# Two layer norms of a pipelined mixing stage move from VectorE to ScalarE

### What is the reference?

```python
h = concat([patches @ conv_w + conv_b + pos, txt], axis=1)     # 64 x 48 x 192
# mixer (L0_attn), on x = layernorm(h)
k, v, sr = ln1(x) @ Wk.T, ln1(x) @ Wv.T, sigmoid(ln1(x) @ Wr.T)   # first norm
y = bi_wkv(decay / T, first / T, k, v)        # running maximum, two scans, both directions
x = x + (sr * y) @ Wo.T
u = layernorm(x) * ln2_w + ln2_b              # second norm
x = x + sigmoid(u @ Wr_f.T) * (square(relu(u @ Wk_f.T)) @ Wv_f.T)
h = h + x
# feed-forward (L0_ffn)
h = h + gelu(layernorm(h) @ W0.T + b0) @ W1.T + b1                # third norm
# then: quantized attention with a batch norm, and a mixture of experts (top 2 of 8)
```

### What does the change do?

`apply` was one VectorE operation for each tile, (x - mean) * rstd. For the second norm of groups 0 to 6 and the third norm of groups 0 to 5, VectorE now forms only -mean * rstd for the three tiles in one small operation, and ScalarE forms rstd * x + shift, one operation for each tile. The groups behind the loop keep the old form. In ScalarE's order the third norm stands between the copies of keys and of values, the second norm between the exponentials and the gelus. VectorE's shift of the third norm stands ahead of the key scan; the application stood behind it.

```diff
-        nm = sb("nm", [P, 1, NT])
+        nm = sb("nm", [P, 3, NT])
...
+                def middle_norms(g):
+                    act.wait_ge(s["nm2"], g + 1)
+                    if g:
+                        act.wait_ge(s["turned3"], g)
+                    for j in range(3):
+                        t = g * 3 + j
+                        act.activation(hx[:, j, :], x1[:, j, :], ACT.Identity, scale=rs[:, MIXED, t:t + 1],
+                                       bias=nm[:, MIXED, t:t + 1]).then_inc(s["norm2"], 1)
+
+                def forward_norms(g):
+                    act.wait_ge(s["nm3"], g + 1)
+                    act.wait_ge(s["turned2"], g + 1)
+                    for j in range(3):
+                        t = g * 3 + j
+                        act.activation(hx[:, j, :], H[:, t, :], ACT.Identity, scale=rs[:, FFN, t:t + 1],
+                                       bias=nm[:, FFN, t:t + 1]).then_inc(s["norm3"], 1)
...
                     keys(i + 1)
+                    if 1 <= i:
+                        forward_norms(i - 1)
                     values(i + 1)
...
                         weights(i + 1)
                         shares(i + 1)
+                    if 0 <= i:
+                        middle_norms(i)
                     if 1 <= i:
                         gelus(i - 1)
...
+                def shifts(n, g, rstd, ready):
+
+                    r = three(g)
+                    v.wait_ge(s[rstd], g + 1)
+                    v.scalar_tensor_tensor(nm[:, n, r], mean[:, n, r, 0], -1.0, rs[:, n, r], ALU.mult, ALU.mult
+                                           ).then_inc(s[ready], 1)
...
                         v.tensor_tensor(x2b[:, :, :], H[:, three(g - 1), :], bcast(bpr[:, :], 3, 1), ALU.add
                                         ).then_inc(s["x2b"], 1)
-                        v.wait_ge(s["turned3"], EARLY if g == END else g)
-                    apply(MIXED, g, x1, "rstd2", "norm2")
+                    if g < END:
+                        shifts(MIXED, g, "rstd2", "nm2")
+                    else:
+                        v.wait_ge(s["turned3"], EARLY)
+                        apply(MIXED, g, x1, "rstd2", "norm2")
...
                     if 1 <= i:
                         finish(i - 1)
+                        shifts(FFN, i - 1, "rstd3", "nm3")
                     prefixes(i + 1)
-                    if 1 <= i:
-                        finished(i - 1)
                     maxima(i + 1)
```

### Where does the old version spend its time?

The page is one execution under the profiler, slowest core; times in us unless marked ns, Lnnn a source line. Parts: engine busy times, 40 slices in busy tenths (PEclk is TensorE's granted clock), DMA queues, the critical chain, the costliest instruction groups (busy, mean ns, idle before and its releaser), DMA issues. The chain is left out here.

```text
span 964.8 us, 14474 instructions
## 1 busy us (share of the span) xinstructions
PE 735.3 (76%) x5189; PEld 572.9 (59%) x5190; DVE 659.0 (68%) x1182; ACT 459.2 (48%) x767; POOL 270.4 (28%) x224
## 2 busy tenths in 40 slices
PE   4949999999999999999646208620491699999990
PEld 3426677767768577776435107410391599999980
DVE  6899989998988993245585999788819522222225
ACT  3424555556565634344597948772530122222223
POOL 2313324150513230000001830000200366666650
PEclk8558999999999999999855555555555699999995
DMA  7200000000000000000000000000380011111117
GB/s 215 53 25 1 25 1 25 1 25 1 25 1 1 1 1 1 0 1 1 1 1 2 1 0 2 1 1 0 85 283 0 25 60 61 60 62 61 54 39 294
DMA packets 17428, 36.13 MB, mean 37 GB/s; under 512 B 4831, under 2 KB 11751, under 8 KB 17248
## 3 DMA queue, kind: packets, MB, share of 16 engines
q1 hardware_dynamic: 12096, 25.31, 8.4%
q0 software_dynamic: 5280, 10.14, 3.5%
HBM read 25.99 MB, written 10.13 MB: 37 GB/s over the span
## 5 line engine op out<-in xcount | busy, mean ns | idle before, releaser
L2221 ACT ACTIVATE xT<-PS 128x256 f32<-128x256 f32 x55 | 21.1, 383 | 155.9 <-PE PS L2167 155.9
L2194 PE MATMUL PS<-W,hT 128*128 x440 | 80.6, 327 | 0.0
L2270 DVE COPY yb<-PS 128x192 f32<-128x192 f32 x55 | 19.7, 357 | 88.6 <-PE PS L2194 88.6
L2150 POOL DMA_INDIRECT y_rows<-yb,rows_to x55 | 64.4, 1171 | 51.2 <-DVE yb L2270 36.1
L399 POOL TENSOR_TENSOR rs<-vp,neghalf 128x3 f32<-128x3 f32 x16 | 19.5, 1216 | 205.0 <-DVE vp L883 198.1
L2194 PEld LDWEIGHTS PS<-W,hT 128*128 128x128 f32 x440 | 70.2, 190 | 0.1
L572 PE MATMUL PS<-hT,wkf 96*128 96x384 f32 x192 | 65.9, 501 | 1.3 <-ACT hT L764 1.3
L1234 POOL TENSOR_TENSOR LA<-LA,rm 112x1152 f32<-112x1152 f32 x16 | 33.8, 2119 | 115.0 <-DVE rm L1461 115.0
L2144 POOL DMA_INDIRECT xb<-x_rows,rows_from x55 | 53.9, 981 | 40.8 <-POOLq L1821 24.4
L541 PE MATMUL PS<-xf,w 96*128 96x384 f32 x192 | 63.9, 489 | 0.0
L2180 PE MATMUL PS<-xT,Wb 128*128 128x128 f32 x440 | 59.9, 280 | 0.0
(11 more groups left out here) (353 smaller groups left out, 1806.3 us busy)
## 6 DMA issues: line engine op xcount, KB each, us to landing
yk<-y_rows SPq DMA_DIRECT2D x8, 576.0 KB, 7.4
W<-in_w SPq DMA_DIRECT2D x1, 3072.0 KB, 20.4
LA<-in_patches SPq DMA_DIRECT2D x7, 384.0 KB, 3.2
x_rows<-X SPq DMA_DIRECT2D x4, 576.0 KB, 18.8
out_dram<-H SPq DMA_DIRECT2D x4, 576.0 KB, 4.0
hc<-in_text SPq DMA_DIRECT2D x8, 192.0 KB, 2.4
W<-in_w SPq DMA_DIRECT2D x2, 768.0 KB, 9.4
W<-in_w SPq DMA_DIRECT2D x2, 512.0 KB, 13.7
```

Of the source, the lines that this page charges most:

```text
L2150: gp.indirect_dma_start(Y_rows, bass.IndirectOffsetOnAxis(blocks["to"][:, b:b + 1], 0), yb[:, b % 2, :], None, bounds_check=2 * B * T - 1, ...
L2194: mm = pe.matmul(PS[:, 6 + par, 0:C], hT[:, par, m * P:(m + 1) * P], W2[:, bass.ds(e * 4 + m, 1), :].rearrange("p a n -> p (a n)"), start= ...
```

### How fast was the old version?

| | before |
|---|---|
| median of three runs | 966.12 us |
| profiled execution | 966.58 us, span 964.8 us |
| busy over the span: TensorE / VectorE / ScalarE / GpSimd | 76% / 68% / 48% / 28% |
| the loop over groups | from about 20 us to about 363 us |
| one step of it | about 43.4 us |

### Faster or slower?

Slower: a run takes 2.2% more time than it did.

The changed kernel takes 986.35 us (median of four runs, 984.76 to 987.86), the kernel before beside it 966.04 us. The ratio is 1.0217, 95% interval 1.0191 to 1.0243: 20.3 us slower. The profiled execution has a span of 982.9 us.

The account below looks back on a forecast made before the run. TensorE was taken to bound the kernel. Six steps with gelus at +3 to +4 us, against -1.2 to -3 us in the first three steps, gave a net of about +1.5 us: 967.6 us, range 961.5 to 972.5.

Parts of the forecast that it names:

- VectorE's shift of the second norm: Second norm on VectorE: a shift of about 0.2 us follows the inverse root at 287.55.
- what bounds the loop: Loop step of 43 us: TensorE, busy 42.96 us, bounds it; work taken off VectorE shows only where TensorE waits for it.
- norm, table load and gelus in a row: ScalarE, six steps with gelus: the norm now precedes table load and gelus, 0.5 to 0.7 us longer each, +3 to +4 us.
- The 0.66 us: TensorE's wait ahead of the second norm's transposes in one loop step, their input ready at 290.47.
- the first step's gain: First step, without gelus: TensorE waits 11.0 us for the second norm, and about 1.2 us of it goes.
- The 1 us each that the next two steps might give back: The two steps after the first, TensorE waiting 1.6 us each: up to 1 us back each as VectorE is relieved.
- the third norm is neutral: Third norm, last step: its shift's wait for GpSimd's power ahead of the key scan cancels against three operations saved.
- the slow side: Six steps lose 1.2 us each, norms and gelus late behind ScalarE's exponentials, nothing comes back: 973 us; slower given 0.19.

### Why was the prediction wrong?

The prediction said 967.6 us, no change, with 0.19 for slower. The kernel came out at 986.35 us, 20.3 us above the one before. Two steps failed: VectorE's shift of the second norm was priced at 0.2 us and took 2.22, and idle time of TensorE was priced at its length, with nothing for the lower clock behind it, which cost 7.5 us.

**The main cause.** The second norm's shift on VectorE runs into GpSimd's product, one operation on 128x1176 elements, and lasts 2.22 us; the norm, the table load and the gelus then follow one another on ScalarE; TensorE, which sets the pace, waits twice in every step with gelus, and in four of these six steps then runs part of its next product at 1.2 GHz. With GpSimd's product held until the shift is formed the kernel took 970.17 us, with the gelu table loaded ahead of the norm 970.59 us, and with both 965.06 us, no slower than before the change. With the third norm moved alone it took 968.55 us.

**The sum, from the trace after.** The six steps with gelus, at TensorE: the transposes of the second norm (ident,hx), then the gelu product of 36 matmuls (w,gl), with start, length and the idle time ahead of them. First the kernel before, where it waits only at three of the transposes:

```profile
116.08 0.86 PE L463 MATMUL PS<-ident,hx 128*96 128x128 f32 x6 [0.95 <-DVE hx L890]
160.38 0.86 PE L463 MATMUL PS<-ident,hx 128*96 128x128 f32 x6 [0.96 <-DVE hx L890]
333.53 0.86 PE L463 MATMUL PS<-ident,hx 128*96 128x128 f32 x6 [1.31 <-DVE hx L890]
```

Then the changed kernel, without the step at 302 us, which has 0.72 and 1.50 us of idle time and a product of 7.80:

```profile
115.92 0.86 PE L463 MATMUL PS<-ident,hx 128*96 128x128 f32 x6 [1.28 <-ACT hx L750]
118.38 6.09 PE L553 MATMUL PS<-w,gl 128*128 128x192 f32 x36 [1.60 <-ACT gl L792]
161.78 0.86 PE L463 MATMUL PS<-ident,hx 128*96 128x128 f32 x6 [0.79 <-ACT hx L750]
164.15 7.80 PE L553 MATMUL PS<-w,gl 128*128 128x192 f32 x36 [1.50 <-ACT gl L792]
209.18 0.86 PE L463 MATMUL PS<-ident,hx 128*96 128x128 f32 x6 [0.72 <-ACT hx L750]
211.54 6.12 PE L553 MATMUL PS<-w,gl 128*128 128x192 f32 x36 [1.50 <-ACT gl L792]
254.89 0.86 PE L463 MATMUL PS<-ident,hx 128*96 128x128 f32 x6 [0.72 <-ACT hx L750]
257.26 7.54 PE L553 MATMUL PS<-w,gl 128*128 128x192 f32 x36 [1.50 <-ACT gl L792]
349.04 1.51 PE L463 MATMUL PS<-ident,hx 128*96 128x128 f32 x6 [2.35 <-ACT hx L750]
351.40 8.24 PE L553 MATMUL PS<-w,gl 128*128 128x192 f32 x36 [0.85 <-ACT gl L792]
```

In a plain step (not at either end of the loop, and without GpSimd's reduction across partitions) the distance between two transposes of the second norm grew from 43.38 us (247.15 to 290.53) to 47.14 us (254.89 to 302.03), by 3.76. It is made of 0.72 us of TensorE idle at the norm, 1.50 us at the gelus, and 1.52 us because the gelu product between took 7.54 us instead of 6.02. Over the six steps with gelus, TensorE's waits at the norm come to 6.58 us against 3.22 before, at the gelus to 8.45 against none, and the six products to 43.59 us against 36.11: 3.4 + 8.4 + 7.5 = 19.3 us. The traces agree with it: the first gelu product behind the loop starts 19.4 us later (413.03 against 393.63). The two profiled spans differ by only 18.1 us (982.9 against 964.8), so behind the loop this execution made up 1.3 us; the medians differ by 20.3.

**Right: what bounds the loop.** TensorE sets the step, and work taken off VectorE shows only at TensorE's waits. The new waits on TensorE are the loss, and VectorE's 8.1 us of saved work show nowhere.

**Right in direction, wrong in size: norm, table load and gelus in a row.** The prediction saw this chain and gave it 0.5 to 0.7 us per step; the two new waits together are 2.22 us in a plain step. It had the norm ready at about 289.2 us in the step where it used to be ready at 290.47, so earlier than before, because it took about 0.2 us for the shift. That is the first failed step. The 2.82 us of the three operations that the shift replaced already held the stall. The kernel before, the timeline of that step and the view of these operations by their tile (durations in nanoseconds as least, median, most):

```profile
287.52 2.26 POOL L425 TENSOR_TENSOR LA<-LA 128x1176 f32<-128x1176 f32 x1
287.65 2.82 DVE L890 TENSOR_SCALAR hx<-x,mean,rs 128x192 f32<-128x192 f32 x3
...
L890 DVE TENSOR_SCALAR hx<-x,mean,rs x24: 366/368/2318, 68.8 to 363.3; 128x192 f32<-128x192 f32 x24
```

One took at most 2.32 us where the median of 24 is 0.37. What is held is whichever operation comes next, and the shift came next. The changed kernel's view of its 13 shifts, seven of the second norm at 2.22 us and six of the third at 0.16:

```profile
L941 DVE SCALAR_TENSOR_TENSOR nm<-mean,rs x13: 163/2219/2222, 69.0 to 345.3; 128x3 f32<-128x3 f32 x13
```

The operation takes 0.16 us alone, and 2.22 us behind the product. With the product held, all 13 are at the short time:

```profile
L943 DVE SCALAR_TENSOR_TENSOR nm<-mean,rs x13: 161/163/165, 69.0 to 334.5; 128x3 f32<-128x3 f32 x13
```

So the norm's end moved later, from 2.92 to 3.71 us behind the end of the power (290.47 against 287.55, 301.97 against 298.26): three ScalarE operations of 1.42 us followed the stall where two VectorE operations of 0.37 us each used to, and TensorE waited 0.72 us at the norm where in plain steps it had waited not at all. The 0.66 us that the prediction took for TensorE's wait there were idle time of its weight loads only; the matmuls ran on without a gap.

The Trainium skill, SBUF — State Buffer, section "SBUF: two separate sides", says that VectorE and GpSimd share one pair of ports under an exclusive lock, which concerns, beside some fast modes of VectorE, a VectorE operation with two inputs in SBUF against a GpSimd operation that reads SBUF: whichever starts first keeps it to its end and the other is fully blocked. Both orders here agree: the shift ended 0.02 us behind the product (2.22 us), and with the product held it was the product that ran on behind VectorE's scan, to 2.1 us past the scan's end (4.42 us instead of 2.26).

**Missed: the clock.** The prediction priced idle TensorE time at its length. In the changed kernel the granted clock fell from 1.00 to a mean of 0.57 over four microseconds, after TensorE had been idle for 0.72 and 1.50 us with only six transposes between. Four of the six gelu products took 7.54 to 8.24 us instead of 6.02; over all six that is 7.5 of the 20 us. In a plain step with one wait, of 0.72 us with the table loaded early or of 0.38 us with GpSimd's product held, the gelu product kept 6.12 us. But two of the six, at 118.38 and 211.54 us, had both waits and still took 6.09 and 6.12 us. And one wait can be enough: of 1.60 us in one step of the kernel with both edits (product 7.80 us), of 2.89 and 1.57 us with the third norm moved alone (7.47 and 7.23), while in the kernel before 1.31 us was followed by a product of 6.02. So the waits make the drop likely; which ones bring it is left open.

**Missed: the first step's gain.** The prediction took 1.2 us off TensorE's wait in the first step. Its shift, too, took 2.22 us: the transposes began at 72.76 us instead of 71.80, 0.2 us of it from work ahead. With the product held they began at 70.65, the 1.2 us forecast, but the next transposes in the order, those of the third norm, began at 103.28 against 103.49 before, so nearly all of the gain was lost again on the way; what set that time is not shown. The 1 us each that the next two steps might give back did not come either: TensorE waited 1.28 and 0.79 us there, against 0.95 and 0.96.

**Nearly right: the third norm is neutral.** It was expected that waiting for the power ahead of the key scan would cancel against the three operations saved. In plain steps it does: from VectorE's variance to its first operation behind scan and norm it takes 3.84 us, against 3.96 before. The wait for the power is 0.96 us, and the three operations of 0.93 us together have become one of 0.16. But in the step where GpSimd reduces across partitions the power can come late: with the third norm moved alone VectorE waited 4.0 us, and the median rose by 2.0 us. In the changed kernel it waited 1.03 us in that step.

**Missed: the slow side.** It was given 973 us, by a norm and gelus that run late because the exponentials hold ScalarE. The place was right and the reason was not: ScalarE had stood idle for 3.80 us when the shift came, and neither the stall nor the clock was in that 973.

### What carries over to other kernels?

Before an operation is replaced by a shorter one on the same engine, look at its longest instance and at what GpSimd does beside it: if the time is a stall and not work, as it was here, the short one inherits it, and whatever is chained behind inherits the delay. Where an engine runs in fixed order, putting a late-arriving item ahead of items that were ready turns its wait into theirs, table load included; here a tiny activation of the next function ahead of the wait moved the load into the idle time and took the kernel from 986.35 to 970.59 us. And a short wait on a saturated TensorE is priced at its length only as long as the granted clock stays up: here 11.8 us of added waits brought 7.5 us more at the lower clock.

### What was not expected of the hardware?

- An operation on 128x3 elements lasted 2.22 us behind a GpSimd product of 2.26 us, 14 times its own 0.16 us, and the product doubled to 4.42 us when a scan on VectorE had started before it.
- ScalarE ran beside both without loss: with the product held, its three norms took 1.43 us while VectorE's scan and GpSimd's product were both under way, against 1.42 us in the changed kernel behind the product. The table load took 1.28 us, and the next gelu began 0.01 us behind it. The Trainium skill, ScalarE: Activation LUTs, section "What ACT_TABLE_LOAD costs", states 1283 ns for the load, which the trace shows, and 2.66 us in all for a switch to another set, which it does not: the gelu started 1.32 us behind the end of the norm (303.29 against 301.97).
- The granted clock came back to 1.00 within the next product. Three of the drops cost 1.5 to 1.8 us each. The fourth came during a wait of 2.35 us, so the transposes behind it ran slow as well (1.51 us instead of 0.86) and the product took 8.24 us: 2.9 us in all.
